# Rank matrix with 2^20 on its diagonal in layer 0, and one-hot blocks split between VectorE and ScalarE in the sums of layers 2 and 3

**Trace summary.** The page is one execution under the profiler, slowest core; times in us unless marked ns, Lnnn a source line. Parts: engine busy times, 40 slices in busy tenths (PEclk is TensorE's granted clock), DMA queues, the critical chain, the costliest instruction groups (busy, mean ns, idle before and its releaser), DMA issues. The chain is left out here.

```text
span 16630.8 us, 342426 instructions
## 1 busy us (share of the span) xinstructions
PE 10307.7 (62%) x106012; PEld 7727.3 (46%) x106013; DVE 9932.4 (60%) x25238; ACT 5046.3 (30%) x9317; POOL 9426.7 (57%) x9803
## 2 busy tenths in 40 slices
PE   4888889999924444444444333338866656666667
PEld 3766666666612222222222233336655545556666
DVE  3222233333325666666666577766767789999996
ACT  1555543333301111111111255535640024422222
POOL 2777776666646777777777644424530024455553
PEclk9999999999965555555555555559975555589998
DMA  3444444343324333333333233323455568843332
GB/s 104 155 148 151 151 132 128 121 128 124 125 43 129 119 126 120 121 125 119 127 119 122 96 109 109 110 68 139 159 144 158 158 188 269 270 129 91 91 91 64
DMA packets 929544, 2153.14 MB, mean 129 GB/s; under 512 B 277078, under 2 KB 294454, under 8 KB 911823
## 3 DMA queue, kind: packets, MB, share of 16 engines
q1 hardware_dynamic: 494774, 1070.80, 21.7%
q0 software_dynamic: 313120, 589.46, 12.1%
q10 hardware_dynamic: 121592, 492.18, 8.1%
HBM read 1066.31 MB, written 1085.40 MB: 129 GB/s over the span
## 5 line engine op out<-in xcount | busy, mean ns | idle before, releaser
L1353 POOL DMA_INDIRECT records_dram<-e1rec,e1slot x3125 | 3403.8, 1089 | 990.6 <-issue 951.3
L652 POOL DMA_INDIRECT g0ring<-rows_dram,g0idx x3125 | 2983.3, 955 | 1610.7 <-issue 932.0
L1308 PE MATMUL e1gp<-e1w,e1hidden 97*128 97x96 f32 x3126 | 786.4, 433 | 2146.9 <-DVEq L1405 1936.1
L1308 PEld LDWEIGHTS e1gp<-e1w,e1hidden 97*128 97x128 f32 x3126 | 695.9, 327 | 2778.5 <-issue 2142.1
L2171 DVE TENSOR_SCALAR t3hot<-r_iota,t3small 128x512 bf16<-128x512 bf16 x4448 | 1740.6, 460 | 19.9
L908 DVE SCALAR_TENSOR_TENSOR g0state<-g0state,g0flag,g0ring 128x48 f32<-128x48 f32 x3125 | 836.1, 268 | 1434.5 <-DMA g0ring<-rows_dram,g0idx 1344.4
L2158 PE MATMUL t3ps<-t3ring,t3hot 128*128 128x144 bf16 x17792 | 1210.1, 226 | 628.6 <-DVE t3hot L2171 628.6
L2115 POOL DMA_INDIRECT granules_dram<-g3rows,g3idx x556 | 540.4, 972 | 1800.7 <-DVE g3idx L2084 1772.9
L2208 POOL TENSOR_TENSOR acc<-acc,t3part 128x192 f32 x1668 | 1081.5, 648 | 752.7 <-ACT t3part L2192 549.3
L2158 PEld LDWEIGHTS t3ps<-t3ring,t3hot 128*128 128x128 bf16 x17792 | 1107.5, 98 | 731.2 <-DVE t3hot L2171 731.2
L896 DVE TENSOR_REDUCE r_pos<-g0ps 128x392 f32 (+1 forms) x784 | 444.3, 567 | 1480.6 <-PE g0ps L864 1480.6
(11 more groups left out here) (401 smaller groups left out, 25226.7 us busy)
## 6 DMA issues: line engine op xcount, KB each, us to landing
records_dram<-g0zero ACTq DMA_DIRECT2D x128, 1320.5 KB
s1ring<-records_dram SPq DMA_DIRECT2D x139, 1216.0 KB
granules_dram<-e1zero ACTq DMA_DIRECT2D x128, 1251.0 KB, 7.2
t2ring<-granules_dram SPq DMA_DIRECT2D x556, 288.0 KB, 2.8
t3ring<-granules_dram SPq DMA_DIRECT2D x556, 288.0 KB, 2.8
g3codes<-dst_codes_dram SPq DMA_DIRECT2D x556, 256.0 KB
spread_dram<-g0zero ACTq DMA_DIRECT2D x130, 1012.5 KB
e1spread<-spread_dram SPq DMA_DIRECT2D x130, 972.0 KB
```

What stands on the lines that cost most here:

```text
L652: gp.indirect_dma_start(ring[:, s, b, :], None, d.rows0, bass.IndirectOffsetOnAxis(ap=idx[:, s, b:b + 1], axis=0)).then_inc(gathered[s], 16)
L1308: last = pe.matmul(gp_ps[q][:, m * 2 * H:(m + 1) * 2 * H], lhsT=hidden[:, q, m * P:(m + 1) * P], rhs=w2[:, :], start=True, stop=True)
L1353: gp.indirect_dma_start(d.records, bass.IndirectOffsetOnAxis(ap=slot[:, s, b:b + 1], axis=0), rec[:, s, b, :], None).then_inc(scattered[s] ...
```

**Timings so far.**

| what | value |
| --- | --- |
| median of 3 runs | 16640.43 us (16628.58 to 16643.48) |
| profiled execution, its time | 16632.5 us |
| span of its profile | 16630.8 us |
| busy over the span | PE 10307.7, PEld 7727.3, DVE 9932.4, ACT 5046.3, POOL 9426.7 us |
| second pass of layer 0 (first to last start of L856) | 2327.6 to 4670.6 us |
| layer 2's sum (first to last start of L1937) | 12394.3 to 13430.9 us |
| layer 3's sum (first to last start of L2171) | 14680.7 to 16486.3 us |
| one pass of L2171 in layer 3's sum, min / median / max | 337 / 342 / 710 ns |
| granted TensorE clock in 2400:4650, 12400:13430, 14700:16480 | 1.00, 0.50, 1.00 |
| PE busy in the same three | 2250.00 of 2250, 628.74 of 1030, 1191.35 of 1780 us |

**Computes.**

```python
def layer0(h, src, dst):                       # largest message of each destination
    e = (h[dst] - h[src]) @ theta_w.T + theta_b + (h @ phi_w.T + phi_b)[src]
    out = segment_max(e, dst, N_NODES)
    return where(isneginf(out), 0.0, out)

def layer2(x, src, dst):                       # edges and one loop a node
    msg = (x @ W)[src] * (dinv[src] * dinv[dst])[:, None]
    return segment_sum(msg, dst, N_NODES) + b

def layer3(h, norm_vals, dst, src):            # src and dst of the edges swapped; 4 relations
    for r in range(4):
        w = where(edge_relation == r, norm_vals, 0.0)
        outs.append(segment_sum(h[src] * w[:, None], dst, N_NODES))
    return concatenate(outs, axis=1) @ W + b
```

**Patch.** Layer 0: `ranker` is the strictly triangular rank matrix `before16` with 2^20 on its diagonal, so the edge's own column gets 2^20 more; the four products with `apart` go, with the steps that made `apart`, and the last copy takes 2^20 off again. Layer 2's sum: VectorE makes the one-hot of 6 of the 8 blocks, ScalarE that of the other two, as relu(1 - |code - index|), with a copy of the codes ahead; one-hot buffers become four deep. Layer 3's sum: VectorE makes 7 of 8 blocks, ScalarE one in the same way, ahead of its copy of the sums out of PSUM.

```diff
         tab, tab_i = sb("tab", [P, 12, NB]), sb("tab_i", [P, NB], I32)
-        score, apart, near = sb("score", [11, 2 * NB + P], BF16), sb("apart", [11, NB], BF16), sb("near", [3 * TC, TC], BF16)
+        score, near = sb("score", [11, 2 * NB + P], BF16), sb("near", [3 * TC, TC], BF16)
         kt = sb("kt", [NB, NB], F16)
-        ones16, before16, ident16 = sb("ones16", [P, P], BF16), sb("before16", [P, P], BF16), sb("ident16", [P, P], BF16)
+        ones16, ranker, ident16 = sb("ones16", [P, P], BF16), sb("ranker", [P, P], BF16), sb("ident16", [P, P], BF16)
         pick = sb("pick", [P, 12])
         ps = ctx.enter_context(nc.psum_tensor("g0ps", [P, 8 * 512], F32))
         cnt = ps[:, 6 * 512:8 * 512]
...
@@ -847,13 +847,11 @@
                           start=True, stop=True).then_inc(scored2, 1)
 
             def find(i, k):
-                u, q, e = k % 2, k // 2 % SLOTS, (k % 2) * CT * P
+                u = k % 2
                 out = ps[:, (4 + k % 4) * 512:(4 + k % 4) * 512 + CT * NB].rearrange("p (b f) -> p b f", f=NB)
                 pe.wait_ge(taken, i * TC + (k + 1))
                 pe.matmul(out, lhsT=near[:, k:k + 1].to_broadcast([3 * TC, P]), rhs=bc(baseT[:, bass.ds(i, 1), :], 1, CT),
                           start=True, stop=False, skip_group_check=True)
-                for t in range(CT):
-                    pe.matmul(out[:, t, :], lhsT=codes[0:11, q, e + t * P:e + (t + 1) * P], rhs=apart[:, :], start=False, stop=False, skip_group_check=True)
                 pe.wait_ge(hots2, i * (2 * TC) + (2 * k + 6))
                 for t in range(CT):
                     pe.matmul(out[:, t, :], lhsT=hot_wT[0:NB, u, t * P:(t + 1) * P], rhs=kt[:, :], start=False, stop=False, skip_group_check=True)
...
                               start=False, stop=False, skip_group_check=True)
                 for t in range(CT):
-                    last = pe.matmul(out[:, t, :], lhsT=before16[:, :], rhs=hot_s[:, u, t, :], start=False, stop=True, skip_group_check=True)
+                    last = pe.matmul(out[:, t, :], lhsT=ranker[:, :], rhs=hot_s[:, u, t, :], start=False, stop=True, skip_group_check=True)
...
 
                 step(v.tensor_copy(ones16[:, :], r.ones[:, :]))
-                step(v.tensor_copy(before16[:, :], r.before[:, :]))
                 step(v.tensor_copy(ident16[:, :], r.ident[:, :]))
+                step(v.scalar_tensor_tensor(ranker[:, :], r.ident[:, :], BIG, r.before[:, :], ALU.mult, ALU.add))
...
                 n = r.iota[0:11, :]
                 sq, high, low, out = (arena[0:11, k * P:(k + 1) * P] for k in range(4))
                 high16 = flat16(4 * P, P)[0:11, :]
-                for one in (1.0, 0.0):
-                    step(v.tensor_tensor(sq, n, n, ALU.mult))
-                    step(v.tensor_scalar(sq, sq, -1.0, one, ALU.mult, ALU.add))
-                    step(v.tensor_copy(high16, sq))
-                    step(v.tensor_copy(high, high16))
-                    step(v.tensor_tensor(low, sq, high, ALU.subtract))
-                    step(v.tensor_scalar(high, high, pick[0:11, 7:8], None, ALU.mult))
-                    step(v.scalar_tensor_tensor(high, low, pick[0:11, 8:9], high, ALU.mult, ALU.add))
-                    for f, (at, wide) in enumerate(((0, NB), (NB, NB), (2 * NB, P)) if one else ((0, NB),)):
-                        step(v.scalar_tensor_tensor(out, n, pick[0:11, f:f + 1], high, ALU.mult, ALU.add))
-                        if one:
-                            step(v.tensor_scalar(score[:, at:at + wide], out[:, 0:wide], pick[0:11, 3 + f:4 + f], None, ALU.subtract))
-                        else:
-                            step(v.tensor_scalar(apart[:, :], out[:, 0:wide], pick[0:11, 3:4], BIG, ALU.subtract, ALU.mult))
+                step(v.tensor_tensor(sq, n, n, ALU.mult))
+                step(v.tensor_scalar(sq, sq, -1.0, 1.0, ALU.mult, ALU.add))
+                step(v.tensor_copy(high16, sq))
+                step(v.tensor_copy(high, high16))
+                step(v.tensor_tensor(low, sq, high, ALU.subtract))
+                step(v.tensor_scalar(high, high, pick[0:11, 7:8], None, ALU.mult))
+                step(v.scalar_tensor_tensor(high, low, pick[0:11, 8:9], high, ALU.mult, ALU.add))
+                for f, (at, wide) in enumerate(((0, NB), (NB, NB), (2 * NB, P))):
+                    step(v.scalar_tensor_tensor(out, n, pick[0:11, f:f + 1], high, ALU.mult, ALU.add))
+                    step(v.tensor_scalar(score[:, at:at + wide], out[:, 0:wide], pick[0:11, 3 + f:4 + f], None, ALU.subtract))
 
                 where, inside = arena[0:3 * TC, 0:TC], arena[0:3 * TC, TC:2 * TC]
                 step(v.tensor_scalar(where, r.iota[0:3 * TC, 0:TC], -3.0, r.part[0:3 * TC, :], ALU.mult, ALU.add))
...
                 v.wait_ge(turned, k + 1)
-                v.tensor_copy(slot_i[0:rows, k * 4 * P:(k * 4 + n) * P], ps[0:rows, k * 512:k * 512 + n * P]).then_inc(turned_back, 1)
+                v.tensor_scalar(slot_i[0:rows, k * 4 * P:(k * 4 + n) * P], ps[0:rows, k * 512:k * 512 + n * P], -BIG, None, ALU.add).then_inc(turned_back, 1)
             v.wait_ge(turned_back, 7)
...
     Q = 4
+    NV = 6
     with ExitStack() as ctx:
         sb = lambda n, s, t=F32: ctx.enter_context(nc.sbuf_tensor("t2" + n, s, t))
-        ring, hot = sb("ring", [P, 4, G, GW], BF16), sb("hot", [P, 2, G, P], BF16)
+        ring, hot = sb("ring", [P, 4, G, GW], BF16), sb("hot", [P, 4, G, P], BF16)
+        who = sb("who", [P, 4, G - NV])
         banks = ctx.enter_context(nc.psum_tensor("t2ps", [P, 4, 512], F32))
         landed = [sem(f"t2_landed{q}") for q in range(4)]
-        summed, hot_ready, taken, dv = (sem("t2_" + n) for n in ("summed", "hot_ready", "taken", "dve"))
+        summed, hot_ready, who_ready, gap_ready, hot_a, taken, dv = (sem("t2_" + n) for n in ("summed", "hot_ready", "who_ready", "gap_ready", "hot_a", "taken", "dve"))
         block = ctx.enter_context(nc.Block())
 
         @block.sync
@@ -1933,10 +1929,28 @@
                     pe.wait_ge(hot_ready, g + 1)
                     pe.wait_ge(taken, g + 1)
                     for b in range(G):
+                        if b == NV:
+                            pe.wait_ge(hot_a, g + 1)
                         for k in range(3):
-                            last = pe.matmul(banks[:, q, 0:H], lhsT=hot[:, q % 2, b, :], rhs=ring[:, q, b, k * H:(k + 1) * H],
+                            last = pe.matmul(banks[:, q, 0:H], lhsT=hot[:, q, b, :], rhs=ring[:, q, b, k * H:(k + 1) * H],
                                              start=b == 0 and k == 0, stop=b == G - 1 and k == 2)
                     last.then_inc(summed, 1)
+
+        @block.scalar
+        def _(act):
+            def onehot(g, u):
+                act.wait_ge(summed, g + 1)
+                act.activation(who[:, u, :], r.dcode[:, bass.ds(g * G + NV, G - NV)], ACT.Copy).then_inc(who_ready, 1)
+                act.wait_ge(who_ready, g + 1)
+                for b in range(NV, G):
+                    last = act.activation(hot[:, u, b, :], r.iota1[:, :], ACT.Abs, bias=who[:, u, b - NV:b - NV + 1], scale=-1.0)
+                last.then_inc(gap_ready, 1)
+                act.wait_ge(gap_ready, g + 1)
+                flat = hot[:, u, NV:, :].rearrange("p b f -> p (b f)")
+                act.activation(flat, flat, ACT.Relu, bias=1.0, scale=-1.0).then_inc(hot_a, 1)
+            with act.Fori(0, NG // Q) as i:
+                for q in range(Q):
+                    onehot(i * Q + q, q)
 
         @block.vector
...
             def onehot(g, u):
-                v.wait_ge(summed, g + 3)
-                v.tensor_tensor(hot[:, u, :, :], bc(r.iota1[:, :].unsqueeze(1), 1, G), bc(r.dcode[:, bass.ds(g * G, G)].unsqueeze(2), 2, P),
+                v.wait_ge(summed, g + 1)
+                v.tensor_tensor(hot[:, u, 0:NV, :], bc(r.iota1[:, :].unsqueeze(1), 1, NV), bc(r.dcode[:, bass.ds(g * G, NV)].unsqueeze(2), 2, P),
                                 ALU.is_equal).then_inc(hot_ready, 1)
 
             def add(g, q, off):
@@ -1955,20 +1969,20 @@
                 part = flat[:, bass.ds(off, H)]
                 step(v.tensor_tensor(part, part, banks[:, q, 0:H], ALU.add))
                 v.sem_inc(taken, 1)
-            onehot(0, 0)
-            onehot(1, 1)
+            for q in range(3):
+                onehot(q, q)
             with v.Fori(0, NG // Q - 1) as i:
                 step.enter(i, Q)
                 offs = load_offsets(nc, v, r.dst_sum, i * Q, Q, (NB - 1) * H)
                 for q in range(Q):
-                    onehot(i * Q + (q + 2), q % 2)
+                    onehot(i * Q + (q + 3), (q + 3) % 4)
                     add(i * Q + q, q, offs[q])
             step.leave(NG // Q - 1)
             i = NG // Q - 1
             offs = load_offsets(nc, v, r.dst_sum, i * Q, Q, (NB - 1) * H)
             for q in range(Q):
-                if q < 2:
-                    onehot(i * Q + (q + 2), q % 2)
+                if q < 1:
```

(43 more changed lines are left out.)

**Outcome.** The edit saved 4.0% of the run time.

The kernel after takes 15978.73 us (median of 4 runs, 15972.54 to 15980.22) against 16637.94 us of the kernel before: ratio 0.9604, 95% interval 0.9587 to 0.962. The profiled execution took 15978.54 us, its span is 15976.8 us, 654 us less than before.

| stretch | before, us | after, us | gain | forecast |
| --- | --- | --- | --- | --- |
| layer 0, second pass (L853) | 2327.2 to 4669.9 | 2324.6 to 4272.0 | 395 | 330 |
| layer 2's sum (L1937, L1935 after) | 12394.3 to 13430.9 | 12006.7 to 12861.1 | 182 | 225 |
| layer 3's sum (L2158, L2176 after) | 14683.0 to 16488.6 | 14119.7 to 15833.7 | 92 | 190 |
| all else | | | -15 | 0 |

What follows compares the result with a forecast made beforehand. TensorE was taken to bound layer 0's second pass, with GpSimd next, and VectorE the sums of layers 2 and 3. Gains of 330, 225 and 190 us made 745 us less, 15,900 us, range 15,800 to 16,040.

Steps and rivals of the forecast that it cites:

- the four products: Layer 0, second pass: they hold TensorE 0.43 us a chunk; 0.42 us counted over 784 chunks, 330 us less.
- The next limit: Layer 0, second pass: GpSimd comes after TensorE, two gathers a chunk, 2.48 us, just under TensorE's 2.56 us.
- the wait that was to go: Layer 2's sum: four buffers instead of two free VectorE from waiting for the products before the last; no separate size.
- The forecast of 1.45 us a group: Layer 2's sum: VectorE sets the pace, 1.87 us a group falls to about 1.45; 225 us less over 556 groups.
- a one-hot of 0.92 us: Layer 2's sum: with six blocks of eight, VectorE's one-hot falls from 1.225 to about 0.92 us a group.
- ScalarE's share of layer 2: Layer 2's sum: ScalarE's four passes take 1.1 to 1.5 us with their waits, about as much as VectorE.
- the pass that goes: Layer 3's sum: one of VectorE's eight passes goes, at its undisturbed 342 ns; 190 us less over 556 groups.
- a surplus from GpSimd's additions: Layer 3's sum: what VectorE's mean pass of 460 ns takes above 342 ns comes with GpSimd's additions and stays.

**Why the prediction was right in direction and sum, and where its terms were off.**

The main cause of the gain is the four products that went from layer 0's second pass. With that part alone the kernel took 16249.67 us against 16627.65 us, and its second pass 1947.3 us instead of 2342.7: 395 of the 654 us by which the profiled span fell. The sum of layer 2 gave 182 and that of layer 3 gave 92 us. Stages that the change doesn't touch got some 15 us longer in all, as they did in the kernel with layer 0's part alone. It shows in three stretches of GpSimd's indirect transfers to HBM between layer 0 and layer 3's sum (1613.5 us before and 1620.4 after, 1031.9 and 1037.0, 1148.5 and 1155.0); why they got longer was not tried.

The forecast was 745 us less, so 15,900 us; it came to 659 less, 15,979 us. That the sum is this close is partly luck: layer 0 was put 65 us too low, layer 2 and layer 3 43 and 98 us too high, and 15 us were lost where none was forecast.

**Layer 0: right in mechanism, too small.** The prediction priced the four products at the 0.43 us between their first start and that of the next product, and took 0.42 off the chunk of 2.99 us. TensorE's chunk fell by 0.55 us, to 2.44. Starts alone didn't show all: from the base product to the next product's start it was 0.44 us with the four products behind it and is 0.30 us without them (3502.02 to 3502.32 us in the kernel after). So they cost 0.43 and another 0.14 at their seam, of which the product behind took 0.02 back. At that seam the weight load of the first of the four had sat idle for 0.33 us in the profile before (250.3 us over 751 chunks):

```profile
3503.58 0.51 PE L853 MATMUL g0ps<-g0arena,g0near 72*128 x1
...
3504.02 0.29 PEld L856 LDWEIGHTS g0ps<-g0apart,g0arena 11*128 11x128 bf16 x4 [0.33 <-issue]
```

Why that load came so late is not shown.

**The next limit was the one named, at the price named.** Two gathers a chunk were put at 2.48 us, and the second pass now takes 2.48 us a chunk. GpSimd's waiting for indices fell from 388.0 to 16.2 us, and VectorE waits 515.4 us for the rows. With 4 of every 24 gathers left out the pass took 1914.8 us, 2.44 us a chunk, which is TensorE's own: of the 0.55 us that TensorE gained, 0.50 arrived, and GpSimd holds the rest, 33 us.

**Layer 2: VectorE sets the pace, as said, but the wait that was to go was none.** The forecast of 1.45 us a group, from 1.87, was made of a one-hot of 0.92 us and of a wait for products that four buffers would end. The one-hot came to 0.96, since its time didn't shrink in step with its blocks: 1225 - 959 = 266 ns a group, 148 us over 556 where the forecast had 170. The wait was none. VectorE's pause of 1.09 us, 138 times, put down to TensorE with 149.9 us before and 150.7 us after, stayed whole. It stands once in a turn of VectorE's loop of four groups, and the trace shows it filled with VectorE's own loop counter, branch and load of four offsets, at the same places before and after to within 0.01 us. With the offsets read ahead of the loop it fell to 0.64 us, no longer had TensorE's name, and the sum went from 854.4 to 791.5 us.

The other 34 us of the gain came in the short pauses between groups, 0.26 instead of 0.34 us. They came from one register operation that makes the value of a wait: with the kernel after's new waits it moved from behind the addition, where VectorE stands still, to ahead of it, where the one-hot still runs. With VectorE's wait set back as for two buffers it moved back behind the addition, the pauses were 0.34 us again, and 35 us were lost, though the products waited for had ended well before. So the deeper buffers gave these 34 us by the placing of an instruction and not by the wait that they were to end.

**ScalarE's share of layer 2: priced right.** Estimated at 1.1 to 1.5 us a group, it took 1.34 us from one copy of the codes to the next where it didn't wait, and waited 109.4 us in all:

```profile
12500.84 0.20 ACT L1943 ACTIVATE t2who<-r_dcode 128x2 f32 x1
...
12502.18 0.20 ACT L1943 ACTIVATE t2who<-r_dcode 128x2 f32 x1
```

**Layer 3: the pass was priced too high, and its neighbour not constant.** The prediction took 0.34 us a group for the pass that goes: the median 342 ns as its undisturbed price, and a surplus from GpSimd's additions that stays as it is. Two things failed. Passes overlap: seven undisturbed ones take 1.93 us, as measured with two of GpSimd's three additions left out, so one is worth 0.265 us, 147 us over 556 groups. The row of before had it already: 4448 passes of 460 ns would be 2046 us one after the other, and they were busy for 1740.6.

And the waiting for GpSimd grew. The kernel after needs 2.76 us for the seven passes and 0.36 for the small pass of 8 columns that has 0.16 undisturbed, 1.03 us lost a group. Before, eight passes would take 2.20 us and took 3.13, so 0.93 us. The 0.10 us more are 56 us, and 147 less 56 is the 92 us measured. A count in the traces bears this out: between 14700 and 16480 us before, and between 14130 and 15820 us after, there are 1644 additions on GpSimd and just as many VectorE passes that take clearly longer than the rest. Before, such a pass is 0.32 us longer on average, as half of the additions that open a group cost only 0.22 to 0.24 us; after, it is 0.35 us, as half of these fall on the small pass and cost it 0.41. That makes 0.96 and 1.05 us a group.

That it is GpSimd is shown by leaving out two of its three additions: the sum fell from 1714.0 to 1361.3 us. That it is not the copy of the sums out of PSUM, which ScalarE now makes later, is shown by putting that copy first: the small pass fell from 359 to 158 ns, the one-hot passes rose from 462 to 488, and the sum lost only 11 us.

The Trainium skill, SBUF — State Buffer, section "SBUF: two separate sides", says that GpSimd and certain VectorE instructions share a port pair that one of them holds for a whole instruction while the other waits. The trace agrees: in the kernel after a small pass that began at 15001.91 us, 0.12 behind an addition of 0.67 us, took 0.57 us and ended at 15002.48, 0.02 behind the addition. On average VectorE lost 0.35 us to an addition of 0.66, so not the whole of its length; what the other half is, isn't shown.

```profile
15001.79 0.67 POOL L2244 TENSOR_TENSOR acc<-acc,t3part 128x192 f32 x1 [1.00 <-ACT t3part L2220]
15001.91 0.57 DVE L2187 TENSOR_SCALAR t3small<-r_kind 128x8 f32 x1
```

**What to carry to other kernels.**

Work that leaves the engine that sets the pace is worth what lies between the starts of its neighbours once it is gone, not its own duration: products can cost more than they show (0.55 us against 0.43), and passes that overlap less (0.265 against 0.342). A pause that comes once in each turn of a loop, whatever the buffers do, is likely to be the loop's own: read its count, and what the engine's own queue does in it, before you believe the engine that it is put down to. Where VectorE and GpSimd work side by side, GpSimd's instructions have a price on VectorE, here about 0.34 us for an addition of 0.65. The other order that was tried moved it to other passes; fewer additions on GpSimd took it away.

**What the runs showed that was not expected.**

The first pass of layer 0, which the change doesn't touch, goes at the pace of the gathers too: with 20 of every 24 gathers it took 1684.4 us instead of 1943.1, though TensorE is busy in 1720.42 of 2100 us there in the kernel before. And the place of one register operation of 40 ns, behind an addition or ahead of it, is worth 0.08 us each time, 34 us over layer 2's sum.
